# A two-layer graph network kernel: scatters that add into an output already holding x1, a first pair of chunks worked one by one, and block sums in alternating PSUM banks

## The chip, the cores and the metric

The kernel runs on one core of one Trainium2 chip. The core has five engines: TensorE (PE in the profile), VectorE (DVE), ScalarE (ACT), GpSimd (POOL) and SyncE (SP), and 16 DMA engines. The metric is the device time of one execution in microseconds.

## The reference

There are 100,000 nodes with 16 features and 50,000 edges, sorted by destination. Each of two layers first normalises its rows and applies a ReLU. The second layer's output is added to x1, the result of the first.

```
h = relu(layernorm(x))
We  = (silu(edge_attr_8 @ W1 + b1) @ W2 + b2).reshape(-1, 16, 16)
msg = einsum('ei,eio->eo', h[src], We)
aggr = segment_sum(msg, dst) / max(count(dst), 1)
out = layernorm(aggr + h @ root + bias) * ln_w + ln_b
x1 = x + silu(out + h)
h = relu(layernorm(x1))
w_m, w_a = edge_attr_16 @ W_msg + b_msg, edge_attr_16 @ W_attn + b_attn    # (E, 16, 16) each
e1, e2 = w_m * h[src][:, :, None], w_a * h[src][:, :, None]
attn = softmax of e2 over the edges with one dst
ft = segment_sum(e1 * attn, dst).sum(axis=1)
result = x1 + ft
```

## The kernel before, in words

The edges are padded to 392 tiles of 128 edges (one edge a partition); eight tiles are a chunk, so there are 49 chunks. Nodes are padded to 98 blocks of 1024 (128 partitions by 8 nodes). All engines run their own instruction streams in `gnn_kernel` and meet by semaphores; the order on each engine is written out by hand.

**Start.** SP loads, for the first pair of chunks, the source indices and two sets of plain node rows (`load_pair`), then constants and the tiles' destinations. POOL gathers the source nodes' rows of x, one indirect DMA for each tile of 128 rows (`gather`, L680), 16 for a pair. ACT clears `agg_tab` with four DMAs (`clear`, L985) and one row of `msg_tab`. DVE works out where each tile's destinations lie (L1253 to L1258), `place_rows`, the centred weights, and then the layernorm of the first pair, both chunks at once: `row_sums` (L1425), `rows_less_mean` (L1431), `pick_tiles`, ACT's squares (L1013), `rows_scaled` (a sum, eleven small operations of a reciprocal root, and L1351). Only then do the products of chunk 0 start (L1359).

**Layer 0 loop.** For each chunk PE makes the edge weights (L766), DVE multiplies and sums (L1359, L1370), PE sums messages by destination block, and SP writes tiles of sums to `agg_tab` (L467). `load_pair` of the pair after next waits for `l0_hx`.

**Between the layers (742 to 901 us).** The nodes are worked in nine groups of 12 blocks (`NB` = 9, the last has two blocks). `block_sums(k)` on PE adds the messages and the loaded `agg_tab` into PSUM banks 0 to 3; it waits until DVE's `mean_and_root(k-1)` (L1556 to L1563) has read those banks. Groups 0 to 3 are half one, the rest half two; each half ends with a reciprocal root (`root_of`). `normalise(k)` is two DVE operations (L1579, L1580); `plus_h(k)` on PE adds h through an identity product in banks 4 to 6 (L869, L870); ACT applies `silu` (L1122); DVE's `residual(k)` makes x1 in `hb` (L1588), and SP stores it to `x1_tab` (L566, `store_x1`) and loads more of x (L560, `load_x`). The groups of half two are worked in a tail after everything else, in the order normalise(4), normalise(5), residual(4), normalise(6), residual(5) and so on.

**Layer 1 loop (901 to 1980 us).** Per chunk there are four steps of two tiles. POOL issues, by turns, eight gathers of x1 rows for a chunk (`gather1`, L711) and eight scatters of finished rows into `ft_tab` for the chunk four before (`scatter1`, L721), one indirect DMA for each tile. Only the last edge of a segment that lies inside its tile is scattered, so no row is written twice. Segments that touch a tile's first or last edge are finished at the end. SP loads parts, flags and destinations (L591 to L594); the running sums that DVE makes for the scatter (`fts`, L1728) wait until the scatter of two chunks before has landed.

**End.** SP loads four tables of the tiles' first and last edges (L639); DVE and ACT join them by scans (L1763 to L1782), PE folds them (L966). At the same time SP loads `ft_tab` in nine pieces (`load_ft`, L650), DVE adds x1 to each (`add_x1`, L1759), SP stores it to the output (`store_out`, L658, L661). After all are stored, POOL scatters the joined rows with seven indirect DMAs (L751); their x1 rows were gathered before (L744).

Of the kernel before, what the change touches and what calls it, by code (L numbers as in the profile page):

```python
# [78 lines left out]
def gnn_kernel(nc, x, src_cols, dst, dst_cols, dst_after, dst_rows, count, ends, end_cols, ea16T, ea8T, W1, b1, W2, b2, root8, bias8, ln_w,  # L79
# [3 lines left out]
    ft_tab = nc.dram_tensor("ft_tab", [N, C], F32, kind="Internal").ap()  # L83
# [7 lines left out]
    with ExitStack() as ctx:  # L91
# [26 lines left out]
        idx_x = sb("idx_x", [EP, EG], I32)  # L118
# [126 lines left out]
        end_x1 = carve(EP, EG * C).rearrange("p (g c) -> p g c", g=EG)  # L245
        fin = [carve(P, NN * C) for _ in range(3)]
# [17 lines left out]
        s_zeroed_ft = sem("s_zeroed_ft")  # L264
# [19 lines left out]
        l0_x = sem2("l0_x")  # L284
        l0_in = sem("l0_in")
# [32 lines left out]
        n_out = sem("n_out")  # L318
        n_in = sem2("n_in")
# [56 lines left out]
        b_x1 = sem("b_x1")  # L376
# [4 lines left out]
        f_in = [sem(f"f_in{k}") for k in range(3)]  # L381
        f_sum = sem("f_sum")
        f_out = [sem(f"f_out{k}") for k in range(3)]

# [33 lines left out]
        ft_blk = ft_tab.rearrange("(j p l) c -> p j (l c)", p=P, l=NL)  # L418
# [8 lines left out]
        def split_cols(i, q):  # L427
            return SPLITC if not (isinstance(i, int) and 2 * i + q == PAIRS - 1) else SPLITC // 2

# [4 lines left out]
        def _(sp):  # L434
            def load_pair(i, q):

                g = 2 * i + q
                if later(i, g - 1):
                    sp.wait_ge(l0_hx, g - 1)
                n = chunks_of(i, q)  # L440
                sp.dma_start(src0[q][:, 0:n * CT], src_cols[:, bass.ds(2 * g * CT, n * CT)]).then_inc(l0_x[q], 16)
# [62 lines left out]

            sp.wait_ge(s_rows, 1)
# [62 lines left out]

            load_agg(0)
# [72 lines left out]

            sp.wait_ge(l1_put[0], 128 * (NCH // 2 + 1))
            sp.wait_ge(l1_put[1], 128 * (NCH // 2))

            def load_ft(k):
                j, n = blocks(k)
                if k >= 3:
                    sp.wait_ge(f_out[k % 3], 16 * (k // 3))
                sp.dma_start(fin[k % 3][:, 0:n * LC].rearrange("p (j m) -> p j m", m=LC), ft_blk[:, j:j + n, :]  # L650
                             ).then_inc(f_in[k % 3], 16)

            def store_out(k):

                j, n = blocks(k)
                sp.wait_ge(f_sum, k + 1)
                whole = n if k < NB - 1 else n - 1
                sp.dma_start(bass.AP(out.tensor, j * BW * C, [[LC, P], [BW * C, whole], [1, LC]]),  # L658
                             fin[k % 3][:, 0:whole * LC].rearrange("p (j m) -> p j m", m=LC)).then_inc(f_out[k % 3], 16)
                if whole < n:  # L660
                    sp.dma_start(bass.AP(out.tensor, (j + whole) * BW * C, [[LC, LAST], [1, LC]]),  # L661
                                 fin[k % 3][0:LAST, whole * LC:n * LC]).then_inc(f_out[k % 3], 16)

            for k in range(3):
                load_ft(k)
            for k in range(NB):
                store_out(k)
                if k + 3 < NB:
                    load_ft(k + 3)
# [3 lines left out]
        def _(pool):  # L673
            def gather(i, q):
                n = chunks_of(i, q)
                pool.wait_ge(l0_x[q], 48 * i + 16 + 16 * n)
                pool.sem_inc(l0_gate, 1)
                for b in range(n):
                    for t in range(CT):
# [3 lines left out]
                                                ).then_inc(l0_got[q], 16)  # L683
# [17 lines left out]
            pool.wait_ge(s_zeroed_ft, 64)  # L701
# [13 lines left out]
            def scatter1(i, d):  # L715
# [22 lines left out]
            pool.wait_ge(l1_F, STEPS)  # L738
            for q in range(2):
                pool.wait_ge(l1_rowd[q], 16 * STEPS)  # L740
                pool.wait_ge(l1_rowl[q], 8 * STEPS)
                pool.wait_ge(l1_rowa[q], 8 * STEPS)
            for g in range(EG):
                pool.indirect_dma_start(out=end_x1[:, g, :], out_offset=None, in_=x1_tab,  # L744
                                        in_offset=bass.IndirectOffsetOnAxis(ap=idx_x[:, g:g + 1], axis=0)
                                        ).then_inc(b_x1, 16)
            for k in range(3):
                pool.wait_ge(f_out[k], 16 * (len(range(k, NB, 3)) + (k == (NB - 1) % 3)))
            pool.wait_ge(b_fc, 1)
            for g in range(EG):  # L750
                pool.indirect_dma_start(out=out, out_offset=bass.IndirectOffsetOnAxis(ap=idx_e[:, g:g + 1], axis=0),  # L751
                                        in_=end_ft[:, g, :], in_offset=None,
# [3 lines left out]
        def _(pe):  # L756
# [33 lines left out]
            def chunk(i, q, b, last=False):  # L790
# [10 lines left out]
                pe.wait_ge(l0_hx, 2 * i + q + 1)  # L801
# [43 lines left out]
            def block_sums(k):  # L845
# [4 lines left out]
                if k >= 1:  # L850
                    pe.wait_ge(n_mean, k)
                for t in range(n):
                    at_ = bank[t // 3][:, t % 3 * LM:(t % 3 + 1) * LM]
# [5 lines left out]
            def plus_h(k):  # L859
                j, n = blocks(k)  # L860
                pe.wait_ge(n_z, k + 1)
                if k >= 1:
                    pe.wait_ge(n_silu, k)
                else:
                    pe.wait_ge(n_msgB, 1)
# [11 lines left out]
            for k in range(NB // 2, NB):  # L877
                plus_h(k)
# [92 lines left out]
        def _(act):  # L971
# [3 lines left out]
            act.wait_ge(s_dload, 16 * 7)  # L975
            act.wait_ge(s_zero, 1)

            agg_flat = agg_tab[0:NJ, :, :].rearrange("j p m -> (j p m)").rearrange("(p k n) -> p k n", p=P, k=28)
            ft_flat = ft_tab.rearrange("n c -> (n c)").rearrange("(p k n) -> p k n", p=P, k=28)

            def clear(flat, zeroed):

                words = flat.shape[-1]
                for k in range(4):
                    act.dma_start(flat[:, 7 * k:7 * k + 7, :],  # L985
                                  zero[:, 0:words].rearrange("p (a n) -> p a n", a=1).broadcast_to([P, 7, words])
                                  ).then_inc(zeroed, 16)

            clear(agg_flat, s_zeroed)
            act.dma_start(msg_tab[T:T + 1, :, :].rearrange("a p c -> (a p) c"), zero[:, 0:C]).then_inc(s_zeroed_row, 16)  # L990
# [64 lines left out]

            act.wait_ge(s_place, 1)
            squares(0, 0)
            hidden(0, 0)
            chunk(0, 0, 0)
            chunk(0, 0, 1)  # L1060
# [8 lines left out]
            clear(ft_flat, s_zeroed_ft)  # L1069
# [8 lines left out]
            act.wait_ge(s_zeroed_ft, 64)  # L1078
# [770 lines left out]
```

## Time and profile before

| | us |
|---|---|
| median of 3 runs (lowest, highest) | 2076.52 (2069.44, 2076.94) |
| the profiled execution, its own time | 2072.52 |
| its span | 2070.4 |
| POOL busy | 1214.9 (59%) |
| DVE busy | 1759.0 (85%) |
| PE busy | 1619.2 (78%) |
| ACT busy | 1154.5 (56%) |

The span is the traced part of the profiled execution; 2.1 us lie around it. Busy time is the time inside instructions: what an engine's sequencer needs between two of them is not in it. A timeline row gives an instruction's start and length, and in brackets the idle time before it and who ended that.

### The profile page before, as it was taken

To read this page: it belongs to the slowest core of one execution; us is meant where nothing else is said; L and a number is where in the kernel's file an instruction comes from. 1 tells how busy PE (TensorE), PEld (TensorE's weight loads), DVE (VectorE), ACT (ScalarE), POOL (GpSimd) and SP (SyncE) were. 2 spreads that over 40 slices of the span, in tenths; PEclk is the share of its full clock that TensorE was granted. 3 is DMA by queue.
4 is the path that set the end of the run, shared out by engine and by line. 5 is a ranking of instruction groups with operands and counts; after the bars stand their busy time and mean duration, and the time that the engine had idled before them with its cause. 6 is when DMAs were issued, how large, how long until landed. Compare 5 with 4: busy or idle time off the path is not lost.

```text
span 2070.4 us, 39049 instructions
## 1 busy us (share of the span) xinstructions
PE 1619.2 (78%) x7733; PEld 1194.6 (58%) x7733; DVE 1759.0 (85%) x3495; ACT 1154.5 (56%) x2603; POOL 1214.9 (59%) x1196
## 2 busy tenths in 40 slices
PE   2688888888888757539989898988989898898911
PEld 1455555555555455317777776777777677777711
DVE  5888888888888849849989999999999999999852
ACT  1434444444444455117767777777777777777720
POOL 6555565655556000044777777777777777777531
PEclk9889999999999978869999999999999999999955
DMA  6533333333333252542222222222222222222165
GB/s 197 178 75 72 75 76 78 72 75 77 75 77 74 61 144 64 141 118 55 74 62 56 80 56 81 57 69 68 60 78 57 81 57 74 64 61 78 33 157 156
DMA packets 287575, 173.11 MB, mean 84 GB/s; under 512 B 103618, under 2 KB 269406, under 8 KB 287384
## 3 DMA queue, kind: packets, MB, share of 16 engines
q1 hardware_dynamic: 230100, 143.95, 24.5%
q0 software_dynamic: 38240, 9.70, 4.9%
q10 hardware_dynamic: 19142, 18.56, 2.7%
q14 instruction: 76, 0.62, 0.1%
q8 instruction: 17, 0.28, 0.1%
HBM read 104.85 MB, written 68.07 MB: 84 GB/s over the span
## 4 chain that ended last, share of the span: by engine, by line
PE 28%; DVE 21%; DMA 15%; issue 13%; ACT 8%; SPq 8%; POOL 6%; ACTq 1%; DVEq 1%; POOLq 0%
DMA arena<-in_dst_dram 9%; PE psum L766 8%; PE psum L786 4%; PE psum L776 3%; ACT arena L1005 3%; POOL ft_tab L721 3%; SPq L591 2%; DMA out_dram<-arena 2%; POOL arena L711 2%; DVE arena L1675 2%; DVE arena L1700 2%; DVE arena L1722 2%; SPq L621 2%; DVE arena L1683 2%; PE psum L925 1%
## 5 line engine op out<-in xcount | busy, mean ns | idle before, releaser
L711 POOL DMA_INDIRECT arena<-x_tab,arena x392 | 380.5, 971 | 311.8 <-DMA arena<-in_src_cols_dram 193.4
L680 POOL DMA_INDIRECT arena<-in_x_dram,arena x392 | 391.9, 1000 | 277.8 <-DMA arena<-in_x_dram 154.3
L721 POOL DMA_INDIRECT ft_tab<-arena x392 | 425.5, 1086 | 132.2 <-issue 112.1
L1675 DVE TENSOR_TENSOR arena<-psum,arena 128x512 f32<-128x512 f32 x392 | 268.5, 686 | 28.3 <-PE psum L894 23.0
L936 PE MATMUL psum<-arena 128*128 128x256 f32 x784 | 236.0, 393 | 41.3 <-ACT arena L1159 41.1
L766 PE MATMUL psum<-w_sb,arena 128*128 128x256 f32 x784 | 230.5, 445 | 34.7 <-ACT arena L997 28.5
L1700 DVE TENSOR_TENSOR_SCAN arena<-arena,psum 128x256 f32<-128x256 f32 x392 | 246.6, 672 | 0.2 <-PE psum L917 0.2
L894 PE MATMUL psum<-wstack,arena 99*128 99x512 bf16 x392 | 151.5, 387 | 85.5 <-DMA arena<-in_dst_dram 76.7
L766 PEld LDWEIGHTS psum<-w_sb,arena 128*128 128x128 f32 x784 | 166.4, 224 | 86.3 <-ACT arena L997 30.1
L947 PE MATMUL psum<-arena 128*128 128x256 f32 x784 | 201.4, 379 | 2.3 <-DVE arena L1683 2.3
L925 PE MATMUL psum<-arena 128*128 128x256 f32 x784 | 202.1, 380 | 0.0
L936 PEld LDWEIGHTS psum<-arena 128*128 128x128 f32 x784 | 140.9, 190 | 96.2 <-ACT arena L1159 81.0
L939 PE MATMUL psum<-arena,ident_sb 128*128 128x256 f32 x588 | 174.9, 379 | 0.0
L1359 DVE TENSOR_TENSOR arena<-psum,arena 128x512 f32<-128x512 f32 x196 | 134.6, 687 | 44.3 <-PE psum L766 41.3
L1165 ACT ACTIVATE arena<-psum 128x512 f32<-128x512 f32 x196 | 117.0, 597 | 87.5 <-PE psum L925 86.1
L997 ACT ACTIVATE arena<-psum,b_sb 64x512 f32<-64x512 f32 x98 | 61.5, 676 | 186.9 <-PE psum L786 186.8
L947 PEld LDWEIGHTS psum<-arena 128*128 128x128 f32 x784 | 148.7, 190 | 23.3 <-DVE arena L1683 3.1
L1728 DVE TENSOR_REDUCE arena<-arena 128x32 f32<-128x512 f32 x196 | 133.6, 681 | 30.3 <-DMA ft_tab<-arena 29.3
L1190 ACT ACTIVATE arena<-psum 128x512 f32<-128x512 f32 x147 | 87.3, 594 | 121.7 <-DVE arena L1722 120.0
L1722 DVE TENSOR_TENSOR arena<-arena 128x512 f32<-128x512 f32 x196 | 134.4, 686 | 9.2 <-ACT arena L1167 8.5
L925 PEld LDWEIGHTS psum<-arena 128*128 128x128 f32 x784 | 134.0, 191 | 10.5 <-issue 0.3
L1407 DVE SCALAR_TENSOR_TENSOR arena<-arena,psum 128x136 f32<-128x136 f32 x391 | 136.4, 349 | 3.1 <-PE psum L776 1.4
(201 smaller groups left out, 3359.5 us busy)
## 6 DMA issues: line engine op xcount, KB each, us to landing
agg_tab<-arena SPq DMA_DIRECT2D x392, 68.0 KB
arena<-flag_tab SPq DMA_DIRECT2D x49, 512.0 KB
arena<-in_dst_dram SPq DMA_DIRECT2D x49, 512.0 KB
row_tab<-arena SPq DMA_DIRECT2D x784, 4.0 KB
agg_tab<-arena ACTq DMA_DIRECT2D x4, 1666.0 KB
arena<-agg_tab SPq DMA_DIRECT2D x8, 816.0 KB, 4.9
arena<-in_x_dram SPq DMA_DIRECT2D x50, 128.0 KB, 2.2
arena<-in_x_dram,arena POOLq DMA_INDIRECT x392
```

The lines of the kernel that those rows point to most:

```text
L680: pool.indirect_dma_start(out=xin[q][:, b, t, :], out_offset=None, in_=x, in_offset=bass.IndirectOffsetOnAxis(ap=src0[q][:, b * CT + t:b * ...
L711: pool.indirect_dma_start(out=rows1[b][:, t, :], out_offset=None, in_=x1_tab, in_offset=bass.IndirectOffsetOnAxis(ap=src1[b][:, t:t + 1], ...
L721: pool.indirect_dma_start(out=ft_tab, out_offset=bass.IndirectOffsetOnAxis(ap=sc1[b][:, t:t + 1], axis=0), in_=fts[b][:, t, :], in_offset= ...
L766: ins = pe.matmul(bank[s % 2][0:P, k * W:(k + 1) * W], hid[b][:, t * P:(t + 1) * P], w2_sb[:, :], start=True, stop=True)
L894: pe.matmul(bank[t][0:P, :], stk[b][:, (2 * s + t) * P:(2 * s + t + 1) * P], wstack[:, :], start=True, stop=True).then_inc(l1_A, 1)
L925: ins = pe.matmul(bank[5][0:P, t * W:(t + 1) * W], Sm[b][:, 2 * s + t, :], ex[q][:, t, :], start=True, stop=True)
L936: ins = pe.matmul(bank[4][0:P, t * W:(t + 1) * W], Lm[b][:, 2 * s + t, :], MT[q][:, t, :], start=True, stop=alone)
L939: ins = pe.matmul(bank[4][0:P, t * W:(t + 1) * W], ident_sb[0:P, 0:P], En[(k - 2) % 8][:, t, 1, :], start=False, stop=True)
L947: ins = pe.matmul(bank[6 + q][0:P, t * W:(t + 1) * W], Sm[b][:, 2 * s + t, :], wv[q][:, t, :], start=True, stop=True)
L1675: V.tensor_tensor(En[k % 8][:, t, :, :].rearrange("p m (o i) -> p m o i", i=C), bank[t][0:P, :].rearrange("p (m o i) -> p m o i", m=2, i=C ...
L1700: ins = V.tensor_tensor_scan(Mx[q][:, h, :], flg[b][:, 2 * s * P:(2 * s + 2) * P], bank[2][:, h * 2 * P:(h + 1) * 2 * P], 0.0, ALU.min, AL ...
L1722: V.tensor_tensor(at, ex[q], Rd[q], ALU.mult).then_inc(l1_at, 1)
```

## The change

Five edits come together.

1. **Output.** `ft_tab`, its clearing by ACT, `load_ft`, `add_x1`, `store_out` and the gathers of x1 at the end (L744) go. SP writes x1 from `hb` to the output between the layers (`fill_out`, one group behind `store_x1`). All scatters (49 x 8 in the loop, 7 at the end) go to the output with `compute_op=ALU.add`. POOL waits for all of `fill_out` before its first scatter, and for all loop scatters before the last seven.
2. **Clearing.** `agg_tab` and the row of `msg_tab` are cleared by SP instead of ACT, once DVE has centred the first chunk (`first_c`).
3. **First pair.** POOL's first gather waits only for the indices; DVE centres and scales chunk 0 alone after 8 gathers, works chunk 0, then `place_rows`, then chunk 1's rows, `pick_tiles`, and chunk 1.
4. **Banks.** Block sums of groups 0 to 3 alternate between banks 0 to 3 and 4 to 7.
5. **Tail.** For groups 5 and 7 DVE adds h itself and ACT's silu works in SBUF; PE's `plus_h` is left for the others.

```
-            clear(ft_flat, s_zeroed_ft)
...
+            def fill_out(k):
+                j, n = blocks(k)
+                whole = n if k < NB - 1 else n - 1
+                sp.dma_start(bass.AP(out.tensor, j * BW * C, [[LC, P], [BW * C, whole], [1, LC]]),
+                             hb[:, j * LC:(j + whole) * LC].rearrange("p (j m) -> p j m", m=LC)).then_inc(n_pre, 16)
...
             for k in range(NB):
                 store_x1(k)
                 if k + 2 < NB:
                     load_x(k + 2)
+                if k >= 1:
+                    fill_out(k - 1)
+            fill_out(NB - 1)
...
+            sp.wait_ge(s_zero, 1)
+            sp.wait_ge(first_c, 1)
+            clear(agg_flat, s_zeroed)
+            sp.dma_start(msg_tab[T:T + 1, :, :].rearrange("a p c -> (a p) c"), zero[:, 0:C]).then_inc(s_zeroed_row, 16)
+            chunk(0, 0, 0)
             sp.wait_ge(s_row, 1)
             sp.wait_ge(s_zeroed, 64)
-            for q in range(2):
-                for b in range(2):
-                    chunk(0, q, b)
+            for c in range(1, 4):
+                chunk(0, c // 2, c % 2)
...
-                    pool.indirect_dma_start(out=ft_tab, out_offset=bass.IndirectOffsetOnAxis(ap=sc1[b][:, t:t + 1], axis=0),
-                                            in_=fts[b][:, t, :], in_offset=None,
-                                            bounds_check=N - 1, oob_is_err=False).then_inc(l1_put[b], 16)
+                    pool.indirect_dma_start(out=out, out_offset=bass.IndirectOffsetOnAxis(ap=sc1[b][:, t:t + 1], axis=0),
+                                            in_=fts[b][:, t, :], in_offset=None, compute_op=ALU.add,
+                                            bounds_check=NOUT - 1, oob_is_err=False).then_inc(l1_put[b], 16)
             for c in range(4):
                 gather1(0, c)
+            pool.wait_ge(n_pre, 16 * (NB + 1))
...
+        def first_bank(k):
+            return 4 * (k % 2) if k < NB // 2 else 0
+        def h_by_pe(k):
+            return k < NB // 2 or (k - NB // 2) % 2 == 0
...
-                if k >= 1:
-                    pe.wait_ge(n_mean, k)
+                if k == 1:
+                    pe.wait_ge(n_msgB, 1)
+                elif k >= 2:
+                    pe.wait_ge(n_mean, k - 1 if k <= NB // 2 else k)
...
+            def half_centred(k, done):
+                n = slice(k * R, (k + 1) * R)
+                link(V.tensor_reduce(tot0[:, n], xin[0][:, k, :, :], X, ALU.add))
+                V.scalar_tensor_tensor(xin[0][:, k, :, :], wide(tot0[:, n], R), -1.0 / C, xin[0][:, k, :, :],
+                                       ALU.mult, ALU.add).then_inc(done, 1)
+            def half_scaled(k, done):
...
+                rstd(y0[:, n], v0[:, n], t0[:, n], tot0[:, n])
...
-            place_rows()
...
-            rows_less_mean(0, 0, row_sums(0, 0))
+            dve.wait_ge(first_got, 128)
+            dve.wait_ge(l0_x[0], loaded(0, 0))
+            half_centred(0, first_c)
+            tile_places()
+            dve.wait_ge(first_sq, 1)
+            half_scaled(0, first_hx)
+            chunk(0, 0, 0)
+            place_rows()
+            dve.wait_ge(l0_got[0], gathered(0, 0))
+            half_centred(1, l0_c)
             pick_tiles()
-            chunk(0, 0, 0)
+            dve.wait_ge(l0_sq, 1)
+            half_scaled(1, l0_hx)
             chunk(0, 0, 1)
...
+                if not h_by_pe(k):
+                    link(ins)
+                    ins = V.tensor_tensor(r, r, rows(hb, k), ALU.add)
+                ins.then_inc(n_z, 1)
...
-            add_x1(0)
-            add_x1(1)
...
-                add_x1(2 + h)
...
-            V.tensor_tensor(end_ft.rearrange("p g c -> p (g c)"), bank[0][0:EP, 0:EG * C],
-                            end_x1.rearrange("p g c -> p (g c)"), ALU.add).then_inc(b_fc, 1)
+            V.tensor_copy(end_ft.rearrange("p g c -> p (g c)"), bank[0][0:EP, 0:EG * C]).then_inc(b_fc, 1)
```

## Rows read from the trace of the kernel before

**Rows 1.** Longest waits from 950 to 1950 us: engine, line, awaited: total us, times, longest.
```profile
POOL arena L711 <- issue: 108.9, 357, 0.3
POOL ft_tab L721 <- issue: 106.7, 350, 0.3
...
PE psum L894 <- DMA arena<-in_dst_dram: 63.6, 47, 2.7
...
DVE arena L1728 <- DMA ft_tab<-arena: 29.3, 40, 0.9
```

**Rows 2.** Busy time by stretch (engine busy us, PE clock, DMA share, GB/s).
```profile
950.00:1950.00 1000.00, 895.17 (x4707) 723.07 (x4706) 938.24 (x1877) 723.96 (x1598) 758.72 (x736) 1.00 0.25 66
...
16.00:42.00 26.00, 1.72 (x4) 1.45 (x5) 16.44 (x39) 4.66 (x5) 19.91 (x21) 1.00 0.92 295
...
825.00:899.00 74.00, 44.20 (x132) 22.17 (x132) 56.10 (x54) 16.07 (x16) 0.00 (x0) 0.83 0.56 154
```

**Rows 3.** POOL's instructions grouped by line and form: count, busy us, mean ns.
```profile
L721 POOL DMA_INDIRECT ft_tab<-arena x392 | 425.5, 1086 | 132.2 <-issue 112.1 <-DVE arena L1728 13.4 <-DMA arena<-in_src_cols_dram 6.7
...
L711 POOL DMA_INDIRECT arena<-x_tab,arena x392 | 380.5, 971 | 311.8 <-DMA arena<-in_src_cols_dram 193.4 <-issue 117.2 <-DVE arena L1728 1.2
...
L751 POOL DMA_INDIRECT out_dram<-arena,idx_e x7 | 6.6, 950 | 67.4 <-DMA out_dram<-arena 65.5 <-issue 1.8
L688 POOL DMA_INDIRECT arena<-in_dst_rows_dram,pickB x1 | 1.0, 974 | 0.3 <-DMA arena<-in_x_dram 0.3
```

**Rows 4.** POOL's two kinds of indirect DMA, line by line: ns min/median/max.
```profile
L721 POOL DMA_INDIRECT ft_tab<-arena x392: 970/993/1490, 973.6 to 1979.0; - x196
...
L711 POOL DMA_INDIRECT arena<-x_tab,arena x392: 940/944/1505, 901.1 to 1913.0; - x196
```

**Rows 5.** Timeline of the start, 2 to 65 us.
```profile
2.39 0.41 SPq L441 DMA_DIRECT2D arena<-in_src_cols_dram  x1
...
6.87 1.11 POOL L680 DMA_INDIRECT arena<-in_x_dram,arena  x1 [6.44 <-DMA arena<-in_x_dram]
...
33.50 0.95 DVE L1425 TENSOR_REDUCE arena<-arena 128x48 f32<-128x768 f32 x1 [8.49 <-DMA arena<-in_x_dram,arena]
...
44.64 0.69 DVE L1359 TENSOR_TENSOR arena<-psum,arena 128x512 f32<-128x512 f32 x1
...
53.31 0.69 DVE L1359 TENSOR_TENSOR arena<-psum,arena 128x512 f32<-128x512 f32 x1 [1.96 <-PE psum L766]
```

**Rows 6.** DVE's busy time in two stretches of the start.
```profile
15.80:22.64 6.84, 6.43 (x16) 1.00 1.04 342
35.34:51.36 16.02, 15.04 (x34) 1.00 0.35 82
```

**Rows 7.** Timeline between the layers, 757 to 902 us.
```profile
757.10 3.60 ACT L1095 ACTIVATE arena<-count_sb,nhiB 128x128 f32<-128x128 f32 x12
...
782.33 0.26 DVE L1556 TENSOR_SCALAR arena<-psum 128x96 f32<-128x96 f32 x1 [2.03 <-PE psum L856]
...
858.17 1.76 DVE L1579 TENSOR_TENSOR arena<-arena 128x1536 f32<-128x1536 f32 x1
...
869.73 1.45 ACT L1122 ACTIVATE arena<-psum 128x1536 f32<-128x1536 f32 x1 [20.92 <-PE psum L870]
...
892.27 2.09 DVE L1588 TENSOR_TENSOR hb<-arena 128x1536 f32<-128x1536 f32 x2 [4.46 <-ACT arena L1122]
...
901.11 0.96 POOL L711 DMA_INDIRECT arena<-x_tab,arena  x1 [171.21 <-DMA arena<-in_src_cols_dram]
```

**Rows 8.** Timeline of the end, 2013 to 2057 us.
```profile
2013.70 1.76 DVE L1759 TENSOR_TENSOR arena<-arena,hb 128x1536 f32<-128x1536 f32 x1
...
2023.59 1.85 DVE L1782 TENSOR_TENSOR arena<-arena 128x784 f32<-128x784 f32 x2
...
2025.49 5.40 PE L966 MATMUL psum<-fold_sb,arena 128*112 128x8 f32 x28 [33.33 <-DVE arena L1782]
...
2055.88 0.98 POOL L751 DMA_INDIRECT out_dram<-arena,idx_e  x1 [65.55 <-DMA out_dram<-arena]
```

More of the change, by code:

```diff
@@ L503, in chunk, with clear @@
                 keep_msg(i, q, b)
+            agg_flat = agg_tab[0:NJ, :, :].rearrange("j p m -> (j p m)").rearrange("(p k n) -> p k n", p=P, k=28)
+            def clear(flat, zeroed):
+                words = flat.shape[-1]
+                for k in range(4):
+                    sp.dma_start(flat[:, 7 * k:7 * k + 7, :],
+                                  zero[:, 0:words].rearrange("p (a n) -> p a n", a=1).broadcast_to([P, 7, words])
+                                  ).then_inc(zeroed, 16)
             sp.wait_ge(s_rows, 1)
@@ L640, in _ @@
                              .rearrange("(g p) w -> p g w", p=EP)).then_inc(b_in, 16)
+            sp.wait_ge(n_pre, 16 * (NB + 1))
             sp.wait_ge(l1_put[0], 128 * (NCH // 2 + 1))
             sp.wait_ge(l1_put[1], 128 * (NCH // 2))
[L646 to L669, printed above, removed]
             sp.wait_ge(b_put, 16 * EG)
@@ L675, in gather @@
                 n = chunks_of(i, q)
-                pool.wait_ge(l0_x[q], 48 * i + 16 + 16 * n)
+                first = isinstance(i, int) and i == 0 and q == 0
+                if first:
+                    pool.wait_ge(first_src, 16)
+                else:
+                    pool.wait_ge(l0_x[q], loaded(i, q))
                 pool.sem_inc(l0_gate, 1)
@@ L682, in gather @@
                                                     ap=src0[q][:, b * CT + t:b * CT + t + 1], axis=0)
-                                                ).then_inc(l0_got[q], 16)
+                                                ).then_inc(first_got if first and b == 0 else l0_got[q], 16)
             gather(0, 0)
@@ L736, in _ @@
                 scatter1(0, c)
[L738 to L748, printed above, removed]
+            pool.wait_ge(l1_put[0], 128 * (NCH // 2 + 1))
+            pool.wait_ge(l1_put[1], 128 * (NCH // 2))
             pool.wait_ge(b_fc, 1)
@@ L800, in chunk @@
                     place_msg(c - 1, 1 - b, 1)
-                pe.wait_ge(l0_hx, 2 * i + q + 1)
+                if first:
+                    pe.wait_ge(first_hx, 1)
+                else:
+                    pe.wait_ge(l0_hx, 2 * i + q + 1)
                 wait_pos(pe, l0_htc, c)
@@ L877, in _ @@
             for k in range(NB // 2, NB):
-                plus_h(k)
+                if h_by_pe(k):
+                    plus_h(k)
             pe.wait_ge(s_wstack, 16 * 9)
@@ L974, in _ @@
             act.wait_ge(s_const, 16 * 5)
[L975 to L990, printed above, removed]
             def hidden(c, b):
@@ L1054, in chunk @@
                     cast(i, q, 0)
+            hidden(0, 0)
+            act.wait_ge(first_c, 1)
+            nc.scalar.activation(sq[:, 0:R, :], xin[0][:, 0, :, :], ACT.Square).then_inc(first_sq, 1)
             act.wait_ge(s_place, 1)
-            squares(0, 0)
-            hidden(0, 0)
             chunk(0, 0, 0)
+            act.wait_ge(l0_c, 1)
+            nc.scalar.activation(sq[:, R:2 * R, :], xin[0][:, 1, :, :], ACT.Square).then_inc(l0_sq, 1)
             chunk(0, 0, 1)
@@ L1120, in silu @@
                 j, n = blocks(k)
-                act.wait_ge(n_zh, k + 1)
-                nc.scalar.activation(rr[:, j * LC:(j + n) * LC], psum[:, 4 * 512:4 * 512 + n * LC], ACT.Silu
-                                     ).then_inc(n_silu, 1)
+                r = rr[:, j * LC:(j + n) * LC]
+                if h_by_pe(k):
+                    act.wait_ge(n_zh, len([u for u in range(k + 1) if h_by_pe(u)]))
+                    nc.scalar.activation(r, psum[:, 4 * 512:4 * 512 + n * LC], ACT.Silu).then_inc(n_silu, 1)
+                else:
+                    act.wait_ge(n_z, k + 1)
+                    nc.scalar.activation(r, r, ACT.Silu).then_inc(n_silu, 1)
             half = NB // 2
@@ L1443, in running @@
                         accumulate(*before(i, q, b), t)
-                if b == 0:
+                if b == 0 and not first:
                     rows_scaled(i, q)
```

79 lines of the change are left out of this document (40 added, 39 removed).

## The prediction

> **What bounds the kernel now.** I began with the longest waits of layer 1 [rows 1], as more than half of the span lies there. POOL's only waits of note are 0.3 us steps of its own issue, 707 of them, 215.6 us together. With 758.7 us inside instructions [rows 2] that makes 974 of 1000 us: POOL never waits for anybody. Yet DVE (938 us busy) waits 40 times for a scatter's landing, 29.3 us together, and PE 63.6 us for loaded destinations. So POOL sets the pace of layer 1 by its instruction count: 392 gathers of 971 ns and 392 scatters of 1086 ns [rows 3], each with 0.30 us. The reader is to see that POOL, third of the four computing engines by busy time, is the bound. Outside of that loop four stretches matter, each with its own limit. At the start DVE waits for 16 gathers [rows 5]; between the layers DVE waits some 2 us a group for block sums and, in the tail, for PE and ACT [rows 7]; at the end POOL sits 65.55 us until the output is stored [rows 8].
>
> **The end.** Nothing of ft_tab and the output is moved there any more, so the chain is the join of the tiles' edges: row tables, scans, fold, seven scatters. Before, DVE's L1782 starts at 2023.59 and its path holds two `add_x1` of some 1.72 us each (the row at 2013.70 is one); two more lie under ACT's exponentials, for 0.2 [rows 8]. Without them L1782 ends at 2025.44 - 3.6 = 2021.8, PE's fold takes 5.4 us more (to 2027.3; the PE has long been idle, so the price stays), DVE's copy 0.3, and POOL starts at some 2028.0 instead of 2055.88. From there to the end of the span were 14.5 us, and are again. Gain 27.9; I take off 0.9 for a later landing: **27**. What was hidden before: POOL's seven gathers of x1 rows and their wait go at no gain; POOL's loop scatters end at 1980 and land long before 2028, so the new wait on them costs nothing.
>
> **The start.** The indices' load is issued at 2.39 and small; if it lands in some 2 us, POOL starts at 4.6 instead of 6.87 [rows 5]. Eight gathers at 1.28 us put the last start near 13.7, landed by 16.2. DVE, free since 10.7 (centring the weights takes 2.5 us from 8.2), then needs 1.0 (half of L1425 and L1431), 2.8 for `tile_places` (with `place_rows`, 4.1, it is the first stretch of [rows 6]) and 3.9 for scaling, a little under the 4.9 that it takes for both chunks ahead of 44.64: chunk 0's first L1359 at 24 instead of 44.64 [rows 5]. Chunk 0 takes 6.7 (44.64 to the second stretch's end), then `place_rows`, moved behind it, to 34.8. The other eight gathers were landed at 33.5 in spite of the clearing, which filled the DMA engines to 0.92 [rows 2, 5]; it now starts 1.5 us later and the gathers 2.3 us earlier, so they still land in time. Centring 1.0, `pick_tiles` 4.6 (the second stretch less scaling and chunk) and scaling 3.9 follow: chunk 1 starts at 44.3 instead of 53.31. Gain **9**. PE's pause before it may bring its 1.2 GHz level back for a few us (cost 1), against the 1.96 us for which DVE waited on PE (gain up to 2). SP's four clearing DMAs and that of the row stand ahead of its `load_pair` of chunk 4, which waits for `l0_hx` until about 44 anyway, as before; behind it are only the loads for chunk 2 and the message store, needed after 50. The sums of chunk 0 wait for the clearing (landed near 41), before SP reaches them. The second clearing, of ft_tab, ran beside chunks 2 and 3; DVE waited there only 2 to 3 us in all, most on a PE at its lower clock. I give its going nothing (0 to 2).
>
> **Between the layers.** Alternating banks take away the 2 us of waiting in groups 1 to 3. Next late is ACT: its hot matrix for group 2 (757.10 plus 3.6 and a Relu of 1.5) is ready at 762.2, so `block_sums(2)` can't start before that, 2.3 us sooner than before; walking the three groups gives 778.0 for the mean of group 3 instead of 782.33: gain 4 [rows 7]. In the tail, from 858.17: DVE pays two more additions of 1.76, PE drops two of its four large `plus_h`. Normalising 4 and 5 takes 8.8; silu(4) ends at +13.0 as before (869.73 and 1.45); then DVE, PE (again from idle, 5.3 to 8 us) and silu(6) give +33 for the last residual's end where it was +36.2 (892.27 and 2.09). Gain 3. Against this `fill_out` adds 6.4 MB. From 825 to 899 the queue moved 154 GB/s at a DMA share of 0.56 [rows 2]; with it that is some 240 GB/s, 0.87. Three pieces of 0.79 MB (store, load, fill) at the clearing's 295 GB/s are 8.0 us for each tail group, while DVE makes one in 5 to 9. Queued in SP's order, the last store of x1 lands near +44.5, and the index loads come behind the last two fills: POOL's first gather at some +47 against +42.9 (901.11), 4 late, the 3 gained already in it. The net of the tail is -4 (bounds -8 and +3), of the stage 0; I take **+1** because the fill of the last groups may drain beside POOL's ten us of gathers. Total without the scatters: 27 + 9 + 1 = 37.
>
> **The scatters.** No row shows an indirect DMA that adds. POOL has no slack for it: each 0.1 us more on L721 is 39 us on the kernel, and 37 / 392 = 0.094 us is where the gain is gone. Bounds from the nearest rows: the instruction hardly depends on how many rows it describes (98 rows 974 ns at L688, 112 rows 950 at L751, 128 rows 970 at least at L721 [rows 3, 4]), which speaks for nothing added (below 0 there is no reason: the same table of offsets is read and the same rows are written). From gather to scatter, itself a step to another kind, it is 0.03 us in the quiet and at the minimum, 0.05 in the median and 0.115 in the mean [rows 3, 4]. I take the nearest quiet step, 0.03 us: 392 x 0.03 = **12 us lost**; ends 0 and 0.115 (45 us). A later landing of the add moves DVE once by its length, not per chunk, as POOL keeps feeding: its scatters and gathers need DVE's results only some 12 us after they are there. Sum against the profiled execution: 2072.5 - 37 + 12 = 2047.5. That execution is 4 us below the median of 2076.5 and within the runs shown (2069 to 2077), so I correct nothing and say 2047.
>
> Each row of an add is read before it is written. By that rule POOL's own instruction could grow, and rival 2 would be the outcome; that 98 and 128 rows take the same 0.97 us speaks against proportionality.
>
> **Rivals.**
> 1. POOL's add instruction is dearer by 0.12 to 0.3 us. Place: every L721, on the bound engine; from 0.094 us on the kernel is slower. For it: the scatter grows from 0.97 to a mean of 1.086 and up to 1.49 when DVE works beside it [rows 4], so work at that spot is stretched; against: the flat dependence on rows. At 0.2 us: 2072.5 - 37 + 78 = 2114.
> 2. The instruction's time doubles, if its length goes with the descriptors: 392 x 1.086 = 426 more, 2461. Equal times at 98 and 128 rows speak against it.
> 3. The add costs between 0.06 and 0.12 us: 2059 to 2083, nearly nothing or nothing left.
> 4. The add costs nothing on POOL, and the fills hide: 2072.5 - 40 = 2032. It is the lower part of my forecast.
> 5. The middle stage is worse: the fills hold up stores, x loads and the first index load by 10 to 15 us more (DMA share would be 0.87), 2060.
> 6. The change doesn't do what it says at the start: the eight gathers don't land by 16 but, as DVE's L1425 saw, near 33, since the clearing catches them: 2056. The clearing waits for them, so this is unlikely.
>
> **How the numbers follow.** The forecast (add of 0 to 0.06 us, 2030 to 2059, rival 4 within) 0.60; rival 3 0.12; rival 1 0.15; rival 2 0.04; rival 5 0.06; rival 6 0.03. A measurement can't tell less than 0.5% (10 us) from no change. Faster by more: forecast, 5, 6 and the lowest part of rival 3, 0.71; within: 0.09, most of rival 3; slower: 0.20. The range 2026 to 2098 leaves out the upper half of rival 1 and rival 2; the likeliest case's own is 2030 to 2059.
>
> **What would show it.** The mean of L721 against 1086 ns decides most: 1.09 to 1.15 for the forecast. POOL's issue waits still fill layer 1. The last seven scatters start 27 to 28 us sooner after the row tables' loads. DVE's first L1359 near 24, the 5th near 44. The mean of group 3 starts 4 us sooner after that of group 0. From the tail's first L1579 to POOL's first L711 some 47 us (before 42.9). If L721 is above 1.18, I am wrong in the sign.

## The result, and the profile after

The changed kernel takes 2252.9 us (median of four runs, 2249.9 to 2256.1); the kernel before, run beside it on the same chip, 2076.7 us (2069.4 to 2077.5). The ratio is 1.0857, 95% interval 1.0827 to 1.0887: 8.6% slower, where I had forecast 2047 us and faster. The time also lies beyond my range (2026 to 2098).

POOL's two groups of layer 1, by line (count, busy us, mean ns, idle before them); they answer to [rows 3]:

```profile
L737 POOL DMA_INDIRECT out_dram<-arena x392 | 649.0, 1656 | 124.5 <-issue 116.5
L727 POOL DMA_INDIRECT arena<-x_tab,arena x392 | 387.4, 988 | 311.6 <-DMA arena<-in_src_cols_dram 193.0
```

The gather is as long as before (988 against 971 ns). The scatter has grown from 1086 to 1656 ns, and 392 x 0.570 = 223.5 us. The same line's instructions one by one, to be put beside [rows 4]:

```profile
L737 POOL DMA_INDIRECT out_dram<-arena x392: 1541/1552/3342, 970.8 to 2198.2; - x196
...
who waited for it (us, times):
  DVE arena L1764: 239.4, 45
```

Minimum and median have grown by 571 and 559 ns, nearly as much as the mean, and the shortest scatter now (1541 ns) is longer than the longest before (1490): this isn't a stretching of some scatters by work beside them, every one is longer. Waits and windows of layer 1, which answer to [rows 1, 2]:

```profile
ACT arena L1195 <- DVE arena L1758: 278.5, 90, 7.1
DVE arena L1764 <- DMA out_dram<-arena: 195.0, 37, 6.2
...
PE psum L961 <- DVE arena L1719: 132.6, 35, 4.6
POOL arena L727 <- issue: 92.3, 303, 0.3
POOL out_dram L737 <- issue: 90.2, 296, 0.3
```

```profile
950.00:1950.00 1000.00, 819.11 (x3893) 642.15 (x3893) 771.38 (x1547) 595.80 (x1323) 805.25 (x608) 0.92 0.29 55
16.00:42.00 26.00, 14.27 (x46) 8.26 (x45) 21.29 (x49) 6.92 (x17) 19.91 (x21) 0.76 0.89 290
825.00:899.00 74.00, 30.65 (x93) 16.17 (x92) 53.72 (x50) 13.94 (x14) 0.30 (x1) 0.70 0.80 223
```

POOL is still the bound of layer 1, more clearly than before: 805.25 us inside instructions and 182.5 us of issue between them make 988 of 1000 us. The long waits stand in the names of ACT (278.5 us for DVE) and DVE (195 us for scatters to land), but POOL's longer scatters are the reason: DVE fell from 938 to 771 us busy, TensorE from 895 to 819 us, and its granted clock from 1.00 to 0.92. Whoever reads only the longest waits finds the victims and not the cause. The page of the profile counts the packets, megabytes and share of time of the queue that POOL's DMAs use, first before, then after:

```profile
q0 software_dynamic: 38240, 9.70, 4.9%
...
q0 software_dynamic: 82592, 9.71, 9.7%
```

Its packets have more than doubled, at the same 9.7 MB.

The start, between the layers and the end, as timelines (start us, duration), for [rows 5, 7, 8]:

```profile
4.95 1.15 POOL L697 DMA_INDIRECT arena<-in_x_dram,arena  x1 [4.52 <-DMA arena<-in_src_cols_dram]
...
18.98 0.55 DVE L1490 TENSOR_REDUCE arena<-arena 128x24 f32<-128x384 f32 x1 [8.42 <-DMA arena<-in_x_dram,arena]
...
26.64 0.69 DVE L1366 TENSOR_TENSOR arena<-psum,arena 128x512 f32<-128x512 f32 x1
...
46.91 0.69 DVE L1366 TENSOR_TENSOR arena<-psum,arena 128x512 f32<-128x512 f32 x1
...
748.13 0.26 DVE L1588 TENSOR_SCALAR arena<-psum 128x96 f32<-128x96 f32 x1 [6.36 <-PE psum L869]
...
776.37 0.25 DVE L1588 TENSOR_SCALAR arena<-psum 128x96 f32<-128x96 f32 x1
...
852.21 1.76 DVE L1611 TENSOR_TENSOR arena<-arena 128x1536 f32<-128x1536 f32 x1
...
898.70 0.97 POOL L727 DMA_INDIRECT arena<-x_tab,arena  x1 [171.56 <-DMA arena<-in_src_cols_dram]
...
2177.38 4.46 SPq L676 DMA_DIRECT2D arena<-row_tab  x4
...
2236.66 1.49 POOL L759 DMA_INDIRECT out_dram<-arena,idx_e  x1 [36.96 <-DVE arena L1811]
```

Three landmarks cut both executions: POOL's first gather of layer 1, the load of the row tables (the end begins), the end of the span.

| us | before | after | difference |
|---|---|---|---|
| start, layer 0, between the layers | 901.1 | 898.7 | -2.4 |
| layer 1 up to the row tables | 1067.6 | 1278.7 | +211.1 |
| row tables to the end | 101.7 | 76.9 | -24.8 |
| span | 2070.4 | 2254.3 | +183.9 |

So 27 of my 37 us were gained; against them stand not 12 but 211 us. Two questions are left: what makes the scatter dearer, and where 8 of the 10 us of start and middle went.

### The profile page after: what moved, and what is told of

The parts are those of the page before. It is cut to its first block, busy times and chain, and to the rows that moved or that the text cites. A ratio compares the mean times of both kernels' runs of the same rounds, so it can differ in the third digit from the quotient of the medians.

```text
span 2254.3 us, 38994 instructions
## 1 busy us (share of the span) xinstructions
PE 1711.5 (76%) x7709; PEld 1248.2 (55%) x7709; DVE 1748.6 (78%) x3502; ACT 1150.6 (51%) x2603; POOL 1442.4 (64%) x1189
## 4 chain that ended last, share of the span: by engine, by line
POOL 34%; issue 19%; PE 18%; DVE 14%; SPq 5%; ACT 5%; DMA 4%; POOLq 1%; ACTq 0%; DVEq 0%
POOL out_dram L737 19%; POOL arena L727 14%; PE psum L774 5%; PE psum L794 3%; PE psum L784 2%; ACT arena L1003 2%; DMA out_dram<-arena 2%; SPq L475 2%; SPq L476 1%; DVE arena L1366 1%; PE psum L831 1%; DVE arena L1358 1%; DVE arena L1355 1%; DVE arena L1236 1%; DVE arena L1235 1%
## 5 line engine op out<-in xcount | busy, mean ns | idle before, releaser
L737 POOL DMA_INDIRECT out_dram<-arena x392 | 649.0, 1656 | 124.5 <-issue 116.5
L727 POOL DMA_INDIRECT arena<-x_tab,arena x392 | 387.4, 988 | 311.6 <-DMA arena<-in_src_cols_dram 193.0
L961 PE MATMUL psum<-arena 128*128 128x256 f32 x784 | 232.6, 424 | 168.4 <-DVE arena L1719 166.1
L961 PEld LDWEIGHTS psum<-arena 128*128 128x128 f32 x784 | 158.6, 208 | 208.4 <-DVE arena L1719 184.2
L950 PE MATMUL psum<-arena 128*128 128x256 f32 x784 | 239.2, 397 | 42.5 <-ACT arena L1164 42.4
L774 PE MATMUL psum<-w_sb,arena 128*128 128x256 f32 x784 | 235.4, 453 | 9.8 <-DVE arena L1366 6.5
L939 PE MATMUL psum<-arena 128*128 128x256 f32 x784 | 216.8, 402 | 0.0
L950 PEld LDWEIGHTS psum<-arena 128*128 128x128 f32 x784 | 143.3, 194 | 101.6 <-ACT arena L1164 85.3
L908 PE MATMUL psum<-wstack,arena 99*128 99x512 bf16 x392 | 167.1, 427 | 31.5 <-DMA arena<-in_dst_dram 22.5
L939 PEld LDWEIGHTS psum<-arena 128*128 128x128 f32 x784 | 145.5, 207 | 13.1 <-issue 0.3
L920 PE MATMUL psum<-ident_sb,arena 128*128 128x128 f32 x784 | 138.9, 306 | 16.7 <-DVE arena L1736 16.1
L920 PEld LDWEIGHTS psum<-ident_sb,arena 128*128 128x128 f32 x784 | 106.8, 157 | 78.0 <-DVE arena L1736 45.3
```

What stands on the lines that cost most here:

```text
L727: pool.indirect_dma_start(out=rows1[b][:, t, :], out_offset=None, in_=x1_tab, in_offset=bass.IndirectOffsetOnAxis(ap=src1[b][:, t:t + 1], ...
L774: ins = pe.matmul(bank[s % 2][0:P, k * W:(k + 1) * W], hid[b][:, t * P:(t + 1) * P], w2_sb[:, :], start=True, stop=True)
L908: pe.matmul(bank[t][0:P, :], stk[b][:, (2 * s + t) * P:(2 * s + t + 1) * P], wstack[:, :], start=True, stop=True).then_inc(l1_A, 1)
L920: ins = pe.transpose(bank[3][0:P, (2 * t + h) * 128:(2 * t + h + 1) * 128], Mx[q][:, h, t * P:(t + 1) * P], ident_sb[:, :])
L939: ins = pe.matmul(bank[5][0:P, t * W:(t + 1) * W], Sm[b][:, 2 * s + t, :], ex[q][:, t, :], start=True, stop=True)
L950: ins = pe.matmul(bank[4][0:P, t * W:(t + 1) * W], Lm[b][:, 2 * s + t, :], MT[q][:, t, :], start=True, stop=alone)
```

## Experiments

The kernel before was run again beside each group of experiments (medians 2070.8 us for runs 1 to 4, 2073.7 for 5 to 8, 2072.1 for 9 and 10), so ratios are what is compared. Each kernel was profiled in one execution.

**1. The changed kernel with scatters that don't add.** Its output lacks x1 in the rows scattered to. The keyword goes at both places, in the loop and at the end; the loop's:

```diff
-  in_=fts[b][:, t, :], in_offset=None, compute_op=ALU.add,
+  in_=fts[b][:, t, :], in_offset=None,
```

> The changed kernel with `compute_op=ALU.add` taken off both scatters and nothing else, so its scatters overwrite the output's rows with ft alone and x1 is missing there. Theory A (the add costs POOL 0.57 us of instruction time on each of 392 scatters, and POOL is the bound of layer 1): POOL's scatter falls back to about 1.09 us in the mean and the kernel to 2253 - 392 x 0.57 = 2030, with 8 us more because the end no longer has POOL so far behind DVE: 2030 to 2040. Theory B (the add is slow because of where it writes and what it reads there: HBM rows of the output, with fill_out and x1 in the same table, whatever the operation): the scatter stays near 1.6 us and the time above 2200. Theory C (the loss is partly the later landing that DVE waits for, not POOL's instruction): between 2050 and 2200 with the scatter's mean below 1.2 us only if landing matters by itself.

2039.9 us, ratio 0.9856 [0.9832, 0.9881]. By one keyword 213 us are gone (0.100 in the ratio, some 208 us). The scatter's group, and DVE's wait for landing scatters from 950 to 1950 us:

```profile
L737 POOL DMA_INDIRECT out_dram<-arena x392 | 422.1, 1077 | 135.5 <-issue 113.1 <-DVE arena L1764 16.6 <-DMA arena<-in_src_cols_dram 5.8
...
DVE arena L1764 <- DMA out_dram<-arena: 35.0, 42, 4.8
```

1077 ns into the output, as 1086 into ft_tab: the other table costs nothing. DVE's wait for landing scatters, 195 us in the same stretch of the changed kernel, is 35.0 us. The rest of the change gains 31 us by the medians; the three stages of the profiled executions give 1.7, 2.0 and 29.5.

**2. The kernel before, with scatters that add, still into ft_tab.**

```diff
-  in_=fts[b][:, t, :], in_offset=None,
+  in_=fts[b][:, t, :], in_offset=None, compute_op=ALU.add,
```

> The kernel before with `compute_op=ALU.add` put on the loop's scatters into the cleared ft_tab, nothing else. Theory A: every scatter 0.57 us dearer, 2076 + 223 = 2300 (2285 to 2305), the same mean as in the changed kernel (1.66 us). Theory B (it is the table that is written): 2076 to 2090. If the other four edits cost something that hides in the changed kernel, this run lies below 2285.

2290.2 us, ratio 1.1055 [1.1023, 1.1087], 219 us more.

```profile
L721 POOL DMA_INDIRECT ft_tab<-arena x392 | 650.2, 1659 | 127.1 <-issue 115.9 <-DVE arena L1728 8.5 <-DMA arena<-in_src_cols_dram 2.7
```

From both sides the adding form alone makes 1.08 into 1.66 us, whatever the table and the rest of the kernel.

**3. What the add costs by itself.** Behind the work of the kernel, with all engines idle, POOL issues eight series of four scatters into a scratch table: plain or adding, 128, 64 or 32 rows, 64 or 256 bytes a row.

```python
for add, rows, words in ((0,128,16),(1,128,16),(1,64,16),(0,128,64),
                         (1,128,64),(1,32,16),(0,64,16),(0,32,16)):
    for _ in range(4):
        pool.indirect_dma_start(out=scratch, ..., compute_op=ALU.add if add else ...)
```

> The kernel before, with scatters into scratch tables appended after its last one, four of each: 128 rows of 64 bytes plain, then adding; 64 rows adding; 128 rows of 256 bytes plain, then adding; 32 rows adding; 64 and 32 rows plain. All else is idle. Theory D (the add costs per row, since each row needs one more read descriptor): plain 0.97 us whatever the rows, adding 1.54 at 128, about 1.25 at 64, 1.1 at 32, and the same for rows of 256 bytes. Theory E (a fixed price for the other form of DMA): adding 1.5 us at 128, 64 and 32 rows. Theory F (price by bytes): the rows of 256 bytes cost four times as much extra.

The second of each series on POOL's timeline, in the order above, with the first of the second series ahead of it:

```profile
2073.03 0.98 POOL L774 DMA_INDIRECT mic<-mic_z,mic_i  x1 [0.30 <-issue]
...
2078.45 1.60 POOL L774 DMA_INDIRECT mic<-mic_z,mic_i  x1 [1.90 <-DMA mic<-mic_z,mic_i]
2080.36 1.55 POOL L774 DMA_INDIRECT mic<-mic_z,mic_i  x1 [0.30 <-issue]
...
2089.60 1.41 POOL L774 DMA_INDIRECT mic<-mic_z,mic_i  x1 [0.30 <-issue]
...
2097.80 1.02 POOL L774 DMA_INDIRECT mic<-mic_z,mic_i  x1 [0.30 <-issue]
...
2105.19 1.57 POOL L774 DMA_INDIRECT mic<-mic_z,mic_i  x1 [0.30 <-issue]
...
2114.56 1.32 POOL L774 DMA_INDIRECT mic<-mic_z,mic_i  x1 [0.30 <-issue]
...
2122.56 0.93 POOL L774 DMA_INDIRECT mic<-mic_z,mic_i  x1 [0.30 <-issue]
...
2128.97 0.87 POOL L774 DMA_INDIRECT mic<-mic_z,mic_i  x1 [0.30 <-issue]
```

Plain: 0.87, 0.93 and 0.98 us for 32, 64 and 128 rows. Adding: 1.32, 1.41, 1.55. The difference is 0.45, 0.48 and 0.57 us: most of it is there at 32 rows, with some 1.3 ns for each row on top. From 32 to 128 rows the plain form grows by 0.11 us and the adding one by 0.23: the part that goes with the rows about doubles. So theory D, a price for each row, holds for some 0.16 of the 0.57 us at 128 rows and no more. Four times the bytes change neither form by more than 0.04 us, so theory F is out. It is mainly a fixed price of the form, though smaller than theory E has it. The first of each adding series is issued when all earlier ones have landed and is as long as the others (1.60, 1.41 and 1.32 us for 128, 64 and 32 rows): the price isn't that of a queue that fills up. Why POOL needs it, no record of these traces shows. This kernel was executed once.

**4. The same sum without adding scatters.** Plain scatters into a cleared ft_tab as before, the output filled with x1 as in the change, and then five direct transfers from memory to memory that add ft_tab onto the output, while the tiles' edges are being joined. The last seven scatters add.

```diff
+  for k in range(5):
+      pool.dma_start(out_rows[160*k:160*k+160, :], ft_rows[160*k:160*k+160, :],
+                     accum_op=ALU.add, max_dma_last_dim=8000).then_inc(f_add, 16)
+  pool.wait_ge(f_add, 80)
   pool.wait_ge(b_fc, 1)
```

> The changed kernel, but the loop's scatters are plain and go into a cleared ft_tab as before (clearing by ACT at its old place); when they have landed, POOL adds ft_tab to the output, which holds x1, with five direct DMAs from memory to memory of 1.28 MB each; only the seven last scatters add. The five must run beside the join of the tiles' edges (some 45 us). Theory A: 2035 to 2045, below both kernels. If POOL's instruction time for an add goes with the number of descriptors (160 rows of 8000 bytes cost little) the five instructions are short; if the adding DMAs run at under 150 GB/s written they end after the fold and the time is 2045 to 2070.

2046.8 us, ratio 0.9870 [0.9842, 0.9898]; nothing of the computation is left out. POOL's timeline at the end:

```profile
1983.20 0.97 POOL L740 DMA_INDIRECT ft_tab<-arena  x1 [0.30 <-issue]
1986.92 5.17 POOL L764 DMA_DIRECT2D out_dram<-ft_tab  x5 [2.74 <-issue]
2029.82 1.53 POOL L769 DMA_INDIRECT out_dram<-arena,idx_e  x1 [37.73 <-DVE arena L1827]
```

All of the adding costs POOL 5.17 us, and the last scatters wait for DVE's join, not for the adds: DVE's last operation ahead of them (L1827) starts at 2028.62, and the slowest of the five landed 30.4 us after its issue, so by 2022. 392 x 0.57 us of adding on the bound are replaced by five transfers that lie wholly beside other work.

**5. The start alone**, in the kernel before (first pair chunk by chunk, clearing of the sums' table by SP; ft_tab still cleared by ACT).

> The kernel before with the start's edits alone: first pair chunk by chunk, SP issues the clearing of the sums' table; ACT still clears ft_tab at its old place, and the end, the middle and the scatters are those of before. Theory P (the prediction's step): the 8.5 to 9 us that the loop of layer 0 starts sooner stay to the end, ratio 0.9955 to 0.9965 (2061 to 2063 against 2070.8), first group's mean 9 us sooner than 751.05. Theory Q: layer 0's loop takes most of them back, as the changed kernel's trace suggests (pair period 27.64 instead of 27.30 us with TensorE granted .92 instead of .94): 2 to 3 us stay, 2068, ratio 0.9985 to 0.999. Pair period and granted clock of 120:700 tell whether the loss comes with these edits or with something else of the change.

2069.9 us, ratio 0.9977 [0.9963, 0.9990]. The time lies between the two theories: 2 to 8 us are left by the interval. In the profiled execution, with 2075.7 us the longest of the twelve, nothing is left at the end of layer 0. There the last scaling of rows starts at 711.94 us against 711.42 before, though the loop's first started at 103.92 against 110.49. Windows of layer 0's pairs (busy us of PE, PE's weight loads, DVE, ACT, POOL; granted clock; DMA share; GB/s), first the kernel before:

```profile
110.49:138.12 27.63, 22.88 (x92) 14.17 (x92) 23.67 (x54) 12.80 (x32) 16.09 (x16) 0.94 0.31 71
...
357.07:384.45 27.38, 22.69 (x92) 14.20 (x92) 23.57 (x53) 12.80 (x32) 16.42 (x17) 0.94 0.35 76
384.45:411.70 27.25, 22.70 (x92) 14.22 (x92) 23.55 (x54) 12.79 (x32) 15.38 (x15) 0.94 0.32 75
```

and with the new start:

```profile
103.92:130.43 26.51, 21.61 (x94) 13.15 (x92) 23.53 (x53) 12.82 (x32) 16.01 (x16) 1.00 0.30 72
130.43:158.91 28.48, 23.91 (x92) 14.60 (x92) 23.68 (x53) 12.80 (x32) 15.57 (x16) 0.86 0.34 77
...
324.11:351.69 27.58, 22.77 (x92) 14.26 (x92) 23.53 (x53) 12.81 (x32) 14.83 (x16) 0.94 0.31 72
351.69:380.47 28.78, 24.21 (x92) 14.70 (x92) 23.62 (x53) 12.80 (x32) 16.35 (x17) 0.87 0.34 77
380.47:408.43 27.96, 23.47 (x92) 14.50 (x92) 23.62 (x53) 12.80 (x32) 15.67 (x15) 0.89 0.32 71
```

Before, all 18 pairs from 165.72 to 657.43 us take 27.2 to 27.4 us at a clock of 0.94. With the new start most take 27.2 to 27.7, but three times (28.48, 28.78 and 28.71 us) the granted clock falls to 0.86 or 0.87, and the pair behind the first two needs 27.8 and 28.0 us at 0.90 and 0.89 before 0.94 is back; behind the third the clock stays at 0.87 to the loop's end. The engines' work is the same in all (92 matmuls, DVE 23.6 us); PE alone is busier, 24.21 against 22.77 us, as more of the pair is at its 1.2 GHz level (that is what a lower mean of the granted clock says). Once a pair PE stands idle some 4.1 us until DVE has scaled the rows, in the kernel before as here. All seven kernels with the new start that were profiled have one to three pairs above 28.3 us behind their third (the changed one 28.46 and 28.69 us), none of the five with the old start has one; runs 3 and 6 have a single pair of 28.1 and 28.2 us at 0.89 there and then hold 0.94. So the bouts go with the new start, in one execution of each kernel; by which property of it, no run tells. Nor is it shown that the clock falls first: in six of the seven a pair of 28.2 us at a clock still 0.94 stands right ahead of a bout (in run 5 none does).

**6. The middle alone**, in the kernel before (alternating banks, every second large addition of the second half on DVE; no fills).

> The kernel before with the middle's edits alone: block sums in alternating banks, and every second plus_h of the second half by DVE; no fills of the output. Theory P (prediction): mean of group 3 4 us sooner, tail from its first normalising to POOL's first gather 39.9 instead of 42.9: 7 us, ratio 0.9965 (2064). Theory Q (as measured in the changed kernel): 3 us for the groups, and in the tail at most 3: 2065 to 2068, ratio 0.997 to 0.9985. Theory R: the tail isn't set by DVE and PE but by the queue of stores and loads, so it stays 42.9: 2068.

2065.5 us, ratio 0.9957 [0.9939, 0.9976]: 9 us, by the interval 5 to 13. The timeline:

```profile
750.60 0.26 DVE L1570 TENSOR_SCALAR arena<-psum 128x96 f32<-128x96 f32 x1 [6.18 <-PE psum L865]
...
778.74 0.25 DVE L1570 TENSOR_SCALAR arena<-psum 128x96 f32<-128x96 f32 x1
...
854.56 1.76 DVE L1593 TENSOR_TENSOR arena<-arena 128x1536 f32<-128x1536 f32 x1
...
893.74 0.96 POOL L718 DMA_INDIRECT arena<-x_tab,arena  x1 [164.08 <-DMA arena<-in_src_cols_dram]
```

Groups 0 to 3 take 28.1 us against 31.3, the tail 39.2 against 42.9: 3.1 and 3.8 us, where I had worked out 4 and 3.

**7. The changed kernel with plain scatters and without the fills** (its output lacks x1).

> The changed kernel with scatters that don't add and without the fills of the output with x1, so the output lacks x1 everywhere. Against the same kernel with the fills (2039.9 us, tail to first gather 46.5): Theory P (prediction): the fills cost 7 us of the tail (47 against 39.9), 2033, ratio 0.982. Theory Q: they are hidden and the tail is bound by DVE and PE: 2039 to 2041, ratio 0.985.

2029.3 us, ratio 0.9779 [0.9759, 0.9798]. The tail from first normalising to first gather, and the window from 825 to 899 us, first with the fills (run 1), then without:

```profile
852.77 1.76 DVE L1611 TENSOR_TENSOR arena<-arena 128x1536 f32<-128x1536 f32 x1
...
899.45 0.98 POOL L727 DMA_INDIRECT arena<-x_tab,arena  x1 [171.74 <-DMA arena<-in_src_cols_dram]
...
825.00:899.00 74.00, 31.18 (x97) 16.68 (x95) 54.27 (x50) 14.26 (x14) 0.00 (x0) 0.70 0.81 224
```

```profile
854.64 1.76 DVE L1606 TENSOR_TENSOR arena<-arena 128x1536 f32<-128x1536 f32 x1
...
893.78 0.97 POOL L723 DMA_INDIRECT arena<-x_tab,arena  x1 [164.29 <-DMA arena<-in_src_cols_dram]
...
825.00:899.00 74.00, 33.06 (x102) 17.48 (x101) 56.10 (x51) 14.26 (x14) 4.00 (x5) 0.71 0.58 161
```

The tail is 39.1 us; with the fills it was 46.7, at a DMA share of 0.81 instead of 0.58. The fills aren't hidden: they cost 7.5 us by the traces. The ratios say 16, with intervals of 4 to 5 us to either side of each; where the rest would come from stays open.

**8. Run 4 with plain last scatters,** x1 of their rows gathered ahead.

> The kernel with plain loop scatters into a cleared table and five direct adding transfers onto the output (2046.8 us, ratio 0.987), now with the last seven scatters plain: x1 of their rows is gathered ahead of them, beside the join, as in the kernel before, and DVE adds it. If an adding scatter costs 0.5 us each on POOL and lands like a plain one: 3.5 to 4 us less, 2043, ratio 0.985. If its price on a quiet chip is hidden: no difference, 0.987. Rival: the seven gathers and their wait are late behind the bulk adds, then 0.987 or above.

2048.3 us, ratio 0.9874 [0.9851, 0.9896]. The seven scatters are back at 0.94 to 0.98 us, and the time is the same as run 4's within its interval: 3.7 us less can't be told by these runs.

**9 and 10. Fills in layer 1.** Run 8 with the fills issued behind SP's first slots of layer 1; run 10 is the same with the old start.

```diff
+  if isinstance(i, int) and 0 <= 8 * i + k - 3 < NB:
+      fill_out(8 * i + k - 3)
```

> The kernel with plain loop scatters into a cleared table, five direct adding transfers and plain last scatters (2048.3 us, ratio 0.9874 [0.9851, 0.9896]), now with the fills of the output moved out of the tail between the layers: SP issues one behind each of its slots 3 to 10 of layer 1, where the DMA share is 0.24. Theory P: the tail shrinks by the 7.5 us by which the kernel without fills was shorter there (39.1 instead of 46.7) and the fills cost nothing in layer 1: 2040, ratio 0.9835. Theory Q: behind the tail they hold up SP's row stores and loads or POOL's gathers by as much: 0.987.

> The same kernel as e9_fills_layer1, but with the start of the kernel before (whole first pair, clearing by ACT). Theory P (the prediction: the start's 9 us are worth 9 us): 9 us slower than e9, 2049. Theory Q (the loop of layer 0 gives the start's gain back, by bouts of pairs at a granted clock of .87 every 7 or 8 pairs, as in every trace with the new start): pairs of layer 0 at 27.24 and 27.38 us throughout with clock .94, last row scaling of layer 0 at 711 instead of 709 to 712, total within 3 us of e9.

2039.0 us, ratio 0.9843 [0.9817, 0.9869], and 2041.1 us, 0.9845 [0.9821, 0.9869]. First gathers at 890.77 and 895.13 us; from there to the row tables 1070.1 and 1062.8 us (run 8: 1067.3). The tail is 39.1 and 39.2 us again. In run 9 the fills cost layer 1 no more than 2.8 us of the 7.5 that the tail gave back. Between these two the new start's worth can't be told from nothing: from the third on run 10's pairs of layer 0 never take more than 27.6 us, and in the profiled executions its layer 1, 7.3 us shorter, more than makes up for the 4.4 us by which it enters late; where that comes from I haven't tested. Both leave nothing of the computation out, are 1.6% faster than the kernel before, and over 9% faster than the changed one.

## Why the prediction was wrong

**The scatters: the step that failed.** The add's price on each scatter was taken as 0.03 us, it is 0.57: 223.5 us on POOL, 211 on the kernel, instead of 12. (The kernel pays less than POOL, for part of it fills waits that POOL still had: its idle time ahead of the scatters other than issue fell from 20.1 to 8.0 us.) The rest of this step held: POOL is the bound, and 211 us for an add of 0.57 us makes some 37 us for every 0.1 us, where I had 39. But I bounded an operation that no row showed, an adding DMA, by rows of operations that don't add. Scatter against gather (0.03 to 0.115 us) says what a change of direction costs; it holds no information on another form. Equal times at 98, 112 and 128 rows argued against a price per row, and run 3 bears that out in the main (1.3 ns a row, at 128 rows 0.16 of the 0.57 us); they say nothing against a fixed one, and the fixed one is most of it. So rival 1 had the right place and sign, with an upper end of 0.3 us too low, and rival 2 (1.086 us more, "doubling") the size too high; the truth lies in a gap that my cases left between them, and a forecast with 0.60 on a nearly free add had no ground. My range was narrower than I wrote, too: its upper end, 2098, is an add of 0.16 us, so it left out not the upper half of rival 1 but three quarters. The rule cited from the Trainium skill (Collectives: The Full Stack, "The bandwidth ceiling: the fold count and why AG ≠ RS ≠ AR") of two read descriptors where a copy has one, which that page states of the collectives' reduce, spoke against the change, and here 44352 more packets on the software queue, some 111 for each of 399 adding scatters, agree with it. I set it aside with an argument that bears on rows only. POOL's instruction itself grew by half and mostly by a fixed amount, so by these runs only the smaller part of its time, the part that goes with the rows, about doubles.

**The end: right.** Row tables to first last scatter: 87.1 us before, 59.3 after, 27.9 less; I had 27.9. What I left out are the last seven scatters themselves, which add too, 1477 against 950 ns: 3.7 us. Net 24.8 instead of 27.

**The start: right in its path, lucky in its size, wrong in what stays.** Everything is some 2.6 us later than I said, because the eight gathers landed at 19.0 and not 16.2: for the last one, from its start to its landing, I took 2.5 us, which no row showed, and it took 4.8. So chunk 1 starts 6.4 us sooner than before (46.91 against 53.31), not 9. The third pair's rows are scaled 8.5 us sooner (101.99 against 110.49), but that is near 9 by luck: in run 5, where ft_tab is still cleared, it is 6.6, so some 2 us of it seem to come from the clearing's going, to which I gave nothing (0 to 2). And I carried the gain through the loop of layer 0 unchanged. At that loop's end 2.5 us were left in the changed kernel, none in run 5's profile; the pairs in and around the bouts of lower clock took the rest. Runs 9 and 10 can't tell the starts apart.

**Between the layers: right in the main.** Groups 28.2 us against 31.3 (3.0 gained, 4 said); tail 46.5 us (47 said). The fills' price, which I put at 7 (47 against 39.9), is 7.5 in run 7. Only the +1 for fills that drain beside the first gathers has nothing to show for it: first gather 2.4 us earlier, with 2.5 of start and 3.0 of groups in it and 3.6 lost in the tail (the rest lies between these landmarks).

## What to carry to other kernels

On an engine that sets the pace by its number of instructions, an edit that changes the form of each of them needs a price for that very form; where the trace has none, the honest range reaches to the doubled instruction and the forecast belongs near even odds. An add that can be done by a few large transfers beside other work shouldn't be paid in each small one. A gain ahead of a long loop is only there behind it if the loop's period stays; look at its period and granted clock.

## What the runs showed of the hardware

- An adding indirect DMA costs POOL 1.32, 1.41 and 1.55 us for 32, 64 and 128 rows, a plain one 0.87, 0.93 and 0.98; rows of 256 bytes cost what rows of 64 do. Next to other work it is 1.66 against 1.08 us in the mean.
- Five direct adding transfers of 1.28 MB from memory to memory cost POOL 5.17 us; the slowest landed 30.4 us after its issue, inside 38 us of other work.
- A loop with the same work in each turn showed two patterns of TensorE's granted clock: with the old start 0.94 nearly throughout at 27.3 us a pair, with the new one bouts at 0.86 or 0.87 and 28.4 to 28.8 us. The 22 pairs of run 5 took 7 us more than those of the kernel before, for one execution of each.
